# Attention scores of the second layer from high and low parts in three reduced-precision passes, in place of fp32 products

## The chip, the cores and the metric

The kernel runs on one core of one Trainium2 chip. The metric is the device time of one execution in microseconds; the median of several executions is given. The kernel before takes 1259.91 us (three runs, 1259.74 to 1263.67).

## The reference

Two layers over x of 8 x 256 x 256. Each adds `s * g` to x, where s is an attention over the layer norm of x and g the silu of a feed-forward network over the same norm (in the second layer a mixture of 16 experts). The change lies in the second layer's attention, which is, cut down:

```python
q = (x @ wq.T).reshape(B, T, 16, 128)      # B = 8, T = 256, 16 heads of 128
k, v = ...                                  # likewise
q = apply_rope(rmsnorm(q, q_norm_w), cos, sin)
k = apply_rope(rmsnorm(k, k_norm_w), cos, sin)
scores = jnp.einsum('bhtd,bhsd->bhts', q, k) * 128 ** -0.5
scores = 50 * jnp.tanh(scores / 50)         # then the causal mask
attn = softmax(scores, axis=-1)
out = jnp.einsum('bhts,bhsd->bhtd', attn, v)
return out.transpose(...) @ wo.T
```

## The kernel before

The program is written engine by engine: each engine has a list of instructions in a fixed order, and they meet through counting semaphores (`wait_ge`, `then_inc`). There is no scheduler; what stands first in an engine's list runs first.

The first layer runs in the first 416 us or so, the experts of the second until about 640 us, and the second layer's attention from there to the end. The attention is 64 passes: 8 pairs of heads ("units"), and for each the 8 sequences of the batch. Pass n handles one sequence and one pair of heads, and it is a software pipeline: while PE projects queries, keys and values for pass n, it makes scores for pass n-1, mixes values for n-2 and projects the output of n-3. The function `unit_pair` of each engine sets the order. On PE (line 974 on) one pass is:

- `project_qk` for the two halves of the sequence (L893 to L895), twelve products of 512 columns;
- `transposes_k` (L916) and `transposes_q` (L925), four products of 128 columns each, for pass n-1;
- `project_v` (L905 to L907), twelve products of 256 columns;
- `mix1` (L948 to L950) for n-2, and `project_o` (L969 to L971) for n-3, twelve products of 256 columns;
- `scores1` (L934, L935) for n-1;
- `transposes_y` (L958) for n-2.

All projections are made "in three": both operands are split into a high part, the value written as float32r (`F32R`, an fp32 format with a shortened mantissa), and a low part, the rest, and three float32r products are summed: high x high, low x high, high x low. The helper `three` (L429 to L432) does this for one operand pair. The scores are not made so: `kT1` and `qT1` are plain fp32 tiles, and PE carries out one fp32 product as two instructions. For each of the two heads `scores1` has one product of 128 keys with 256 queries (L934) and one of the other 128 keys with the last 128 queries (L935), since the causal mask leaves nothing of the rest.

What scores need is made by two engines. ScalarE's `step` copies the two halves of the projection out of PSUM (`xs`, L1312), then the values (`v1`, L1317, which waits for `project_v`), then in `key_query` the transposed queries (`qT1`, L1335), and then runs `scores_exp` (L1293, L1295), `out_hi` (L1346) and `numerators` (L1341). VectorE's list makes the squares and their sums (L1817, L1819), the mean squares (L1824), then in `key_T` the transposed keys times `qk_scale` (`kT1`, L1829), then `heads_out1` (L1836, L1838), the sum over units (L1879), in the first 32 passes the combination of expert outputs (L1848, two instructions), in half of the passes the low part of the next weights (L1381, `bw_l`), and at last the low part of the transposed outputs (L1381, `yT1l`). POOL makes the inverse roots and the mask.

Of the kernel before, what the change touches and what calls it, by code (L numbers as in the profile page):

```python
# [23 lines left out]
F32R = mybir.dt.float32r  # L24
I32 = mybir.dt.int32
BF16 = mybir.dt.bfloat16
ALU = mybir.AluOpType
ACT = mybir.ActivationFunctionType
AX = mybir.AxisListType

P = 128
NB, T, D = 8, 256, 256
# [9 lines left out]
NU = H1 // 2  # L42
# [14 lines left out]
def build(nc, x, pack_qk, pack_vo, pack_w1, pack_w3, pack_w2, pack_attn, pack_experts, pack_shared, gate_b, q_norm, k_norm,  # L57
          rope_cosT, rope_sinT, ident_c, hadamard_c, stairs_c, tri_mul_c, q_row_c, k_rows_c, before_c, route_c, out):
    ctx = ExitStack()
    with ctx:  # L60
        def sem(name):
            return ctx.enter_context(nc.semaphore(name))

        def sb(name, shape, dt=F32, stack=ctx):
            return stack.enter_context(nc.sbuf_tensor(name, shape, dt))
# [3 lines left out]
        trio, more = six[:, 0:3, :], six[:, 3:6, :]  # L69
# [4 lines left out]
        qk_scale = sb("qk_scale", [P, H1])  # L74
# [10 lines left out]
        def region(start, end):  # L85

            at = [start]

            def put(name, shape, dt=F32):
                size = math.prod(shape[1:]) * (2 if dt == BF16 else 4)  # L90
                t = nc.alloc_sbuf_tensor_at(name, shape, dt, offset=at[0])
                at[0] += (size + 31) // 32 * 32
                assert at[0] <= end, (name, at[0], end)
                return t
            return put
# [84 lines left out]
        sbb = region(XT_END, LATE)  # L180
# [5 lines left out]
        qn = sbb("qn", [P, 2, TT, 2, E1])  # L186
        ssq, msq, rstd = sbb("ssq", [P, 2, TT, 4]), sbb("msq", [P, 2, 8]), sbb("rstd", [P, 2, 8])
        v1 = sbb("v1", [P, 4, TT, 2, E1 + 1])
        qT1, kT1 = sbb("qT1", [P, 2, 2, T]), sbb("kT1", [P, 2, 2, T])
        pT1 = sbb("pT1", [P, 2, 2, 3 * P])  # L190
        rden1 = sbb("rden1", [P, 2, TT, 2])
        y1 = sbb("y1", [P, 2, TT, 2, E1])
        yT1h, yT1l = sbb("yT1h", [P, 2, 2, T], F32R), sbb("yT1l", [P, 2, 2, T], F32R)
        sbb = region(LATE + 4 * 4096, TOP)
        yg = sbb("yg", [P, 2, TOPK, D])
        th_g = sbb("th_g", [P, TT * D])

# [38 lines left out]

        qk1_ps, v1_ps, qT1_ps, kT1_ps, s1_ps, y1_ps, yT1_ps, o1_ps = (sem(n) for n in (
            "qk1_ps", "v1_ps", "qT1_ps", "kT1_ps", "s1_ps", "y1_ps", "yT1_ps", "o1_ps"))
        xs_sb, sq_sb, v1_sb, qT1_sb, tanh1, exp1, yT1h_sb, bw_hi = (sem(n) for n in (
            "xs_sb", "sq_sb", "v1_sb", "qT1_sb", "tanh1", "exp1", "yT1h_sb", "bw_hi"))  # L240
        ssq_sb, msq_sb, rstd_sb, qn_sb, masked1 = (sem(n) for n in ("ssq_sb", "msq_sb", "rstd_sb", "qn_sb", "masked1"))
        kT1_sb, rden1_sb, y1_sb, yT1l_sb, acc1, bw_lo = (sem(n) for n in (
            "kT1_sb", "rden1_sb", "y1_sb", "yT1l_sb", "acc1", "bw_lo"))

        sh_hi, sh_lo, tile_rows, tables_made, experts_loaded = (sem(n) for n in (
            "sh_hi", "sh_lo", "tile_rows", "tables_made", "experts_loaded"))
# [12 lines left out]
        def after(eng, s, value):  # L259

            if isinstance(value, int) and value <= 0:
                return
            eng.wait_ge(s, value)
# [163 lines left out]
        def _(pe):  # L427
# [358 lines left out]
            t = NB - 1  # L786
# [98 lines left out]
            s_b = trio[:, 0:2, :]  # L885
            y_b = more[:, 0:2, :]

            def project_qk(n, i, tt):
                b, par = i % NB, (i // NB) % 2
                w = [v[:, 0:1024].rearrange("p (k c) -> p k c", k=KD) for v in bw[par]]  # L890
                c = slice(b * T + tt * P, b * T + (tt + 1) * P)
                for k in range(KD):
                    pe.matmul(banks[tt][:, :], xT1h[:, k, c], w[0][:, k, :], start=k == 0, stop=False)  # L893
                    pe.matmul(banks[tt][:, :], xT1l[:, k, c], w[0][:, k, :], start=False, stop=False)  # L894
                    last = pe.matmul(banks[tt][:, :], xT1h[:, k, c], w[1][:, k, :], start=False, stop=k == KD - 1)  # L895
                last.then_inc(qk1_ps, 1)
# [30 lines left out]

            def scores1(n, i):
                r = i % 2
                pe.wait_ge(qT1_sb, n + 1)  # L930
                pe.wait_ge(kT1_sb, n + 1)
                after(pe, tanh1, n)
                for h in range(2):
                    pe.matmul(s_b[:, 0, h * T:(h + 1) * T], kT1[:, r, h, 0:P], qT1[:, r, h, :], start=True, stop=True)  # L934
                    last = pe.matmul(s_b[:, 1, h * P:(h + 1) * P], kT1[:, r, h, P:T], qT1[:, r, h, P:T],  # L935
                                     start=True, stop=True)
                last.then_inc(s1_ps, 1)

            def mix1(n, i):
# [34 lines left out]
            def unit_pair(w, first):  # L974
                for i in range(2 * NB):
                    n = 2 * NB * w + i
                    if i % NB == 0:
                        pe.wait_ge(bw_lo, 4 * (2 * w + i // NB + 1))
                    after(pe, v1_sb, n)
                    project_qk(n, i, 0)  # L980
                    after(pe, acc1, n - 3)
                    if first and i == 1:
                        pe.wait_ge(y2_sb, NS + NTILE)
                    project_qk(n, i, 1)
                    if not first or i >= 1:
                        if not first or i >= 3:
                            pe.wait_ge(yT1l_sb, n - 2)
                        transposes_k(n - 1, i - 1)
                        transposes_q(n - 1, i - 1)
                    pe.wait_ge(xs_sb, 2 * n + 1)  # L990
                    project_v(n, i)
                    if not first or i >= 2:
                        mix1(n - 2, i - 2)
                    pe.wait_ge(xs_sb, 2 * n + 2)
                    if not first or i >= 3:
                        project_o(n - 3, i - 3)
                    if not first or i >= 1:
                        scores1(n - 1, i - 1)
                    if (not first or i >= 2) and n < NU * NB - 1:
                        pe.wait_ge(qT1_sb, n)  # L1000
                        transposes_y(n - 2, i - 2)

            unit_pair(0, True)
# [2 lines left out]
            n = NU * NB  # L1006
            transposes_k(n - 1, -1)
            transposes_q(n - 1, -1)
            scores1(n - 1, -1)
            transposes_y(n - 3, -3)  # L1010
            mix1(n - 2, -2)
# [13 lines left out]
        def _(act):  # L1025
# [182 lines left out]
            t = NB - 1  # L1208
# [96 lines left out]
            def step(n, i, first, last_unit, next_unit, final):  # L1305
                def live(lag):
                    return not first or i >= lag
                for tt in range(TT):
                    act.wait_ge(qk1_ps, 2 * n + tt + 1)
                    if tt == 0:  # L1310
                        after(act, qT1_ps, n - 1)
                    act.activation(xs[:, i % 2, tt, :, :, :].rearrange("p s h e -> p (s h e)"), banks[tt][:, :],  # L1312
                                   ACT.Copy).then_inc(xs_sb, 1)
                act.wait_ge(v1_ps, n + 1)
                if first and i == 0:
                    act.wait_ge(pow_made, N_POW + 7)
                act.activation(v1[:, i % 4, :, :, 0:E1], banks[0][:, :].rearrange("p (t h e) -> p t h e", t=TT, h=2),  # L1317
                               ACT.Copy).then_inc(v1_sb, 1)
                if live(1):
                    key_query(n - 1, i - 1)  # L1320
                if not last_unit and 3 <= i % NB < 7:
                    unit_hi(next_unit, (i // NB + 1) % 2, i % NB - 3)
                if final and i < NB:
                    gate_tanh_out(i)
                if live(1):
                    scores_exp(n - 1, i - 1)
                if n < NU * NB - 1:
                    if live(2):
                        out_hi(n - 2, i - 2)
                    if live(1):  # L1330
                        numerators(n - 1, i - 1)

            def key_query(n, i):
                act.wait_ge(qT1_ps, n + 1)
                act.activation(qT1[:, i % 2, :, :].rearrange("p h t -> p (h t)"), trio[:, 2, :], ACT.Copy)\  # L1335
                   .then_inc(qT1_sb, 1)

            def numerators(n, i):
                act.wait_ge(tanh1, n + 1)
# [17 lines left out]
            unit_pair(NU // 2 - 1, False, True)  # L1357

            n = NU * NB
            key_query(n - 1, -1)  # L1360
            numerators(n - 2, -2)
            scores_exp(n - 1, -1)
            out_hi(n - 3, -3)
# [6 lines left out]
        def _(dve):  # L1370
# [6 lines left out]
            def f32(ap):  # L1377
                return ap.bitcast(F32)

            def lo(out, full, hi):  # L1380
                return dve.tensor_tensor(out=out, in0=full, in1=f32(hi), op=ALU.subtract)  # L1381
# [322 lines left out]
            t = NB - 1  # L1704
# [120 lines left out]
                                  scalar1=1.0 / E1, scalar2=RMS_EPS, op0=ALU.mult, op1=ALU.add).then_inc(msq_sb, 1)  # L1825

            def key_T(n, i, unit):
                dve.wait_ge(kT1_ps, n + 1)
                dve.tensor_tensor(out=kT1[:, i % 2, :, :], in0=more[:, 2, :].rearrange("p (h t) -> p h t", h=2),  # L1829
                                  in1=qk_scale[:, bass.ds(2 * unit, 2)].unsqueeze(2).to_broadcast([P, 2, T]),  # L1830
                                  op=ALU.mult).then_inc(kT1_sb, 1)

            def heads_out1(n, i):
                dve.wait_ge(y1_ps, n + 1)
# [82 lines left out]
            n = NU * NB  # L1917
# [261 lines left out]
```

## Time and profile before

| what | value |
|---|---|
| median of three runs | 1259.91 us |
| profiled execution: its own time | 1262.89 us |
| profiled execution: span from first to last instruction | 1261.1 us |
| mean granted TensorE clock | 0.996 |
| PE busy | 1217.7 us (97%) |
| PE weight loads busy | 1072.9 us (85%) |
| VectorE busy | 848.5 us (67%) |
| ScalarE busy | 602.7 us (48%) |
| POOL busy | 499.1 us (40%) |

The profile is of one execution. Busy times are sums of instruction records; PE's records overlap, because a product's record stays open while its results drain, so the time that a product costs is read from one start to the next, not from its record. A record of ScalarE or VectorE, too, is longer than the distance at which the next instruction of that engine can start.

### The profile page before, as it was taken

The numbers are of one execution on the slowest core, as the hardware profiler recorded it, in microseconds if no ns is written. First come the engines' busy times: TensorE is split into PE (matmuls) and PEld (weight loads), VectorE is DVE, ScalarE is ACT, GpSimd is POOL, SyncE is SP. The second block draws the span as 40 slices with busy tenths as digits, with TensorE's granted clock in tenths as the row PEclk, the third lists the DMA queues.
The fourth block names the chain that finished last, engine by engine and source line by source line (L and its number), as shares of the span: only waits on it lengthen the run. The fifth ranks groups of instructions, "written<-read, shape, count | busy, mean of one in ns | idle before, by whom it ended". The sixth has DMA issues, their size and how long they took to land.

```text
span 1261.1 us, 26966 instructions
## 1 busy us (share of the span) xinstructions
PE 1217.7 (97%) x10122; PEld 1072.9 (85%) x10122; DVE 848.5 (67%) x1706; ACT 602.7 (48%) x1353; POOL 499.1 (40%) x489
## 2 busy tenths in 40 slices
PE   5999999999998999999989999999999999999997
PEld 4788888888887777777779999999999999999996
DVE  5646776676677444344458878787886766777686
ACT  3434434433443455555545455454555545555543
POOL 2121433433424300000057767767764444444443
PEclk9999999999999999999999999999999999999999
DMA  6764325415129433333221201101110100000001
GB/s 221 287 227 160 125 74 189 156 48 185 52 77 360 157 106 105 105 102 109 80 101 30 63 26 60 34 27 59 33 61 1 34 1 1 1 2 1 1 26 43
DMA packets 62847, 111.29 MB, mean 88 GB/s; under 512 B 6912, under 2 KB 35456, under 8 KB 61184
## 3 DMA queue, kind: packets, MB, share of 16 engines
q1 hardware_dynamic: 56576, 92.77, 20.9%
q0 software_dynamic: 6144, 16.79, 4.2%
q8 instruction: 84, 1.38, 0.5%
q14 instruction: 43, 0.35, 0.1%
HBM read 49.37 MB, written 60.16 MB: 87 GB/s over the span
## 4 chain that ended last, share of the span: by engine, by line
PE 87%; DVE 7%; issue 2%; DMA 2%; ACT 1%; POOL 1%; SPq 0%; POOLq 0%; DVEq 0%
PE bank L816 8%; PE six L833 6%; PE bank L895 4%; PE bank L893 4%; PE bank L894 4%; PE six L934 4%; PE bank L430 4%; PE bank L432 3%; PE bank L431 3%; PE bank L971 2%; PE bank L969 2%; PE bank L970 2%; PE bank L906 2%; PE bank L905 2%; PE bank L907 2%; PE six L935 2%
## 5 line engine op out<-in xcount | busy, mean ns | idle before, releaser
L1817 DVE TENSOR_TENSOR sq<-xs 128x512 f32<-128x512 f32 x128 | 131.0, 1024 | 39.3 <-ACT xs L1312 39.3
L2037 POOL TENSOR_TENSOR rstd<-msq,half_pow 128x8 f32<-128x8 f32 x64 | 106.0, 1657 | 95.7 <-DVE msq L1824 93.9
L1293 ACT ACTIVATE pT<-six,rstd 128x256 f32<-128x256 f32 x128 | 60.8, 475 | 169.0 <-PE six L935 169.0
L2049 POOL TENSOR_TENSOR pT<-pT,tri_mul 128x512 f32<-128x512 f32 x64 | 82.0, 1281 | 142.6 <-ACT pT L1341 142.6
L816 PE MATMUL bank<-experts,xT 128*128 x316 | 109.5, 469 | 0.8 <-ACT xT L1237 0.8
L1964 POOL TENSOR_TENSOR hid_l<-hid,hid_h 128x256 fp32r<-128x256 f32 x64 | 48.4, 757 | 147.3 <-ACT hid_h L1070 147.2
L893 PE MATMUL bank<-bw_h,xT1h 128*128 128x512 f32 x256 | 105.6, 413 | 0.8 <-ACT v L1317 0.8
L1381 DVE TENSOR_TENSOR yT1l<-six,yT1h 128x512 fp32r<-128x512 f32 x64 | 44.3, 692 | 84.6 <-ACT yT1h L1346 84.6
L895 PE MATMUL bank<-bw_l,xT1h 128*128 128x512 f32 x256 | 100.3, 392 | 0.0
L894 PE MATMUL bank<-bw_h,xT1l 128*128 128x512 f32 x256 | 100.0, 390 | 0.0
L2040 POOL TENSOR_TENSOR qn<-xs,rstd 128x256 f32<-128x256 f32 x128 | 91.6, 737 | 5.0
L1819 DVE TENSOR_REDUCE ssq<-sq 128x4 f32<-128x512 f32 x128 | 87.8, 686 | 4.4
L1317 ACT ACTIVATE v<-bank 128x512 f32<-128x512 f32 x64 | 38.3, 598 | 108.7 <-PE bank L907 108.7
L1312 ACT ACTIVATE xs<-bank 128x512 f32<-128x512 f32 x128 | 78.0, 609 | 11.7 <-PE bank L895 4.4
L2075 POOL MEMSET v<- 128x16 f32 x1 | 0.1, 130 | 210.4 <-PE six L833 210.4
L833 PE MATMUL six<-experts,zT 128*128 x316 | 81.5, 380 | 1.2 <-DVE zT L1761 1.2
L2069 POOL DMA_INDIRECT yg<-cells_scratch,slots_all x64 | 75.2, 1176 | 14.9 <-issue 14.9
L934 PE MATMUL six<-qT,kT 128*128 128x256 f32 x256 | 76.5, 380 | 2.8 <-ACT qT L1335 1.9
L969 PE MATMUL bank<-bw_h,yT1h 128*128 128x256 f32 x256 | 76.9, 300 | 2.2 <-DVE yT1l L1381 2.1
L430 PE MATMUL bank<-xT0h,w_h 128*128 128x256 f32 x256 | 76.0, 297 | 1.4 <-DVE w_l L1573 1.4
L905 PE MATMUL bank<-bw_h,xT1h 128*128 128x256 f32 x256 | 77.3, 302 | 0.0
L1765 DVE TENSOR_TENSOR u<-bank,h 128x176 f32<-128x176 f32 x79 | 27.0, 341 | 70.7 <-ACT h L1228 70.7
(295 smaller groups left out, 3913.5 us busy)
## 6 DMA issues: line engine op xcount, KB each, us to landing
cells_scratch<-zeros SPq DMA_DIRECT2D x8, 4352.0 KB
xg<-cells_scratch SPq DMA_DIRECT2D x79, 128.0 KB, 2.1
cells_scratch<-y SPq DMA_DIRECT2D x79, 128.0 KB, 1.7
experts<-pack_experts_dram SPq DMA_DIRECT2D x16, 608.0 KB
raw<-pack_attn_dram SPq DMA_DIRECT2D x8, 1024.0 KB, 5.0
w_full<-pack_w_dram SPq DMA_DIRECT2D x2, 1024.0 KB, 10.5
out_dram<-x_all SPq DMA_DIRECT2D x8, 256.0 KB, 2.1
xT_scratch<-xT1h_c SPq DMA_DIRECT2D x7, 256.0 KB, 2.1
```

The source lines that it names most:

```text
L430: pe.matmul(o, wh, mh, start=first, stop=False)
L816: last = pe.matmul(banks[j % 2][:, 0:2 * HE], xT[:, j % 2, k, :], weights(e, k * 2 * HE, 2 * HE), start=k == 0, stop=k == KD - 1)
L833: last = pe.matmul(six[:, 4 + r, 0:D], zT[:, r, c, :], w, start=c == 0, stop=c == 1)
L893: pe.matmul(banks[tt][:, :], xT1h[:, k, c], w[0][:, k, :], start=k == 0, stop=False)
L894: pe.matmul(banks[tt][:, :], xT1l[:, k, c], w[0][:, k, :], start=False, stop=False)
L895: last = pe.matmul(banks[tt][:, :], xT1h[:, k, c], w[1][:, k, :], start=False, stop=k == KD - 1)
L905: pe.matmul(o[:, tt, :], xT1h[:, k, c], w[0][:, k, :], start=k == 0, stop=False)
L934: pe.matmul(s_b[:, 0, h * T:(h + 1) * T], kT1[:, r, h, 0:P], qT1[:, r, h, :], start=True, stop=True)
L969: pe.matmul(o[:, tt, :], yT1h[:, r, h, c], w[0][:, h, :], start=h == 0, stop=False)
L1817: dve.tensor_tensor(out=sq[:, tt, :], in0=x_qk, in1=x_qk, op=ALU.mult).then_inc(sq_sb, 1)
L2037: pool.tensor_tensor(out=rstd[:, r, :], in0=msq[:, r, :], in1=half_pow[:], op=ALU.pow).then_inc(rstd_sb, 1)
L2040: last = pool.tensor_tensor(out=qn[:, r, tt, :, :], in0=xs[:, r, tt, 0, :, :], in1=rstd[:, r, 4 * tt:4 * tt + 2].unsqueeze(2).to_broadcast ...
```

## The change

High and low parts of the transposed queries and of the scaled transposed keys take the place of `qT1` and `kT1`. ScalarE writes the keys' high part, `kT1h`, in two instructions of 256 columns with the scale as a per-partition operand, and then the queries' high part. VectorE takes the high part from the scaled keys with two `scalar_tensor_tensor` (`kT1l`), and from the queries with one `tensor_tensor` (`qT1l`). `scores1` calls `three` for each of its four products, so that it has twelve float32r instructions where it had eight. The semaphores `qT1_sb` and `kT1_sb` become `qkT1h_sb` (high parts, two counts for each pass) and `qkT1l_sb` (low parts).

```diff
             def scores1(n, i):
                 r = i % 2
-                pe.wait_ge(qT1_sb, n + 1)
-                pe.wait_ge(kT1_sb, n + 1)
+                pe.wait_ge(qkT1l_sb, 2 * n + 2)
                 after(pe, tanh1, n)
                 for h in range(2):
-                    pe.matmul(s_b[:, 0, h * T:(h + 1) * T], kT1[:, r, h, 0:P], qT1[:, r, h, :], start=True, stop=True)
-                    last = pe.matmul(s_b[:, 1, h * P:(h + 1) * P], kT1[:, r, h, P:T], qT1[:, r, h, P:T],
-                                     start=True, stop=True)
+                    three(s_b[:, 0, h * T:(h + 1) * T], kT1h[:, r, h, 0:P], kT1l[:, r, h, 0:P],
+                          qT1h[:, r, h, :], qT1l[:, r, h, :], True, True)
+                    last = three(s_b[:, 1, h * P:(h + 1) * P], kT1h[:, r, h, P:T], kT1l[:, r, h, P:T],
+                                 qT1h[:, r, h, P:T], qT1l[:, r, h, P:T], True, True)
                 last.then_inc(s1_ps, 1)
...
-            def key_query(n, i):
+            def key_query(n, i, unit):
+                act.wait_ge(kT1_ps, n + 1)
+                for h in range(2):
+                    last = act.activation(kT1h[:, i % 2, h, :], more[:, 2, h * T:(h + 1) * T], ACT.Copy,
+                                          scale=qk_scale[:, 2 * unit + h:2 * unit + h + 1])
+                last.then_inc(qkT1h_sb, 1)
                 act.wait_ge(qT1_ps, n + 1)
-                act.activation(qT1[:, i % 2, :, :].rearrange("p h t -> p (h t)"), trio[:, 2, :], ACT.Copy)\
-                   .then_inc(qT1_sb, 1)
+                act.activation(qT1h[:, i % 2, :, :].rearrange("p h t -> p (h t)"), trio[:, 2, :], ACT.Copy)\
+                   .then_inc(qkT1h_sb, 1)
...
             def key_T(n, i, unit):
-                dve.wait_ge(kT1_ps, n + 1)
-                dve.tensor_tensor(out=kT1[:, i % 2, :, :], in0=more[:, 2, :].rearrange("p (h t) -> p h t", h=2),
-                                  in1=qk_scale[:, bass.ds(2 * unit, 2)].unsqueeze(2).to_broadcast([P, 2, T]),
-                                  op=ALU.mult).then_inc(kT1_sb, 1)
+                dve.wait_ge(qkT1h_sb, 2 * n + 1)
+                for h in range(2):
+                    last = dve.scalar_tensor_tensor(out=kT1l[:, i % 2, h, :], in0=more[:, 2, h * T:(h + 1) * T],
+                                                    scalar=qk_scale[:, 2 * unit + h:2 * unit + h + 1],
+                                                    in1=f32(kT1h[:, i % 2, h, :]), op0=ALU.mult, op1=ALU.subtract)
+                last.then_inc(qkT1l_sb, 1)
+                dve.wait_ge(qkT1h_sb, 2 * n + 2)
+                lo(qT1l[:, i % 2, :, :].rearrange("p h t -> p (h t)"), trio[:, 2, :],
+                   qT1h[:, i % 2, :, :].rearrange("p h t -> p (h t)")).then_inc(qkT1l_sb, 1)
```

The rest of the diff declares the four new tiles, two of them in a region that held free space, renames the semaphores, and passes the unit's number to `key_query`.

The new order on ScalarE, in one pass of the attention between the copies of the projection and the scores' tanh. Before (xs and v the copies out of PSUM, qT the transposed queries, pT the scores):

```order
L1312 ACTIVATE xs<-bank 128x512 x2
L1317 ACTIVATE v_161<-bank 128x4x128
L1335 ACTIVATE qT_162<-six 128x512
L1293 ACTIVATE pT_164<-six,rstd 128x256
L1295 ACTIVATE pT_164<-six,rstd 128x128
```

And now, ScalarE at the same place of the changed program (kT1h and qT1h the high parts):

```order
L1313 ACTIVATE xs<-bank 128x512 x2
L1318 ACTIVATE v_161<-bank 128x4x128
L1337 ACTIVATE kT1h<-six,qk_scale 128x256 x2
L1341 ACTIVATE qT1h<-six 128x512
L1294 ACTIVATE pT_164<-six,rstd 128x256
```

Two instructions for the keys stand between the copy of the values and that of the queries.

VectorE in the same pass, before (msq the mean squares, kT the scaled keys, rden and y the normalised outputs, s_acc the sum over units, g the experts' combination):

```order
L1824 TENSOR_SCALAR msq<-ssq 128x8
L1829 TENSOR_TENSOR kT_163<-six,qk_scale 128x512
L1836 RECIPROCAL rden_165<-six 128x4
L1838 TENSOR_TENSOR y_166<-six,rden_165 128x512
L1879 TENSOR_TENSOR s_acc<-bank,s_acc 128x512
L1848 SCALAR_TENSOR_TENSOR g_138<-yg,prob_all,g_138 128x256 x2
```

And now:

```order
L1830 TENSOR_SCALAR msq<-ssq 128x8
L1836 SCALAR_TENSOR_TENSOR kT1l<-six,qk_scale,kT1h 128x256 x2
L1387 TENSOR_TENSOR qT1l<-six,qT1h 128x512
L1847 RECIPROCAL rden_165<-six 128x4
L1849 TENSOR_TENSOR y_166<-six,rden_165 128x512
L1890 TENSOR_TENSOR s_acc<-bank,s_acc 128x512
```

One instruction became three, all of them ahead of what `heads_out1` does, and all of them behind ScalarE's.

PE at the scores, now (six is the PSUM tile; before, the same place held L934, L935, L934, L935, each of them two instructions on the engine):

```order
L972 MATMUL bank<-bw_l,yT1h 128x256
L431 MATMUL six<-qT1h,kT1h 128x256
L432 MATMUL six<-qT1h,kT1l 128x256
L433 MATMUL six<-qT1l,kT1h 128x256
L431 MATMUL six<-qT1h,kT1h 128x128
L432 MATMUL six<-qT1h,kT1l 128x128
L433 MATMUL six<-qT1l,kT1h 128x128
```

These six come twice, once for each head.

## Rows read from the trace of the kernel before

**Rows 1.** Page: busy time, share of the span and instructions of each engine.

```profile
PE 1217.7 (97%) x10122; PEld 1072.9 (85%) x10122; DVE 848.5 (67%) x1706; ACT 602.7 (48%) x1353; POOL 499.1 (40%) x489
```

**Rows 2.** Busy time by stretch: PE, PEld, DVE, ACT, POOL, clock, DMA.

```profile
660.00:1235.00 575.00, 575.00 (x4089) 536.21 (x4089) 446.83 (x706) 304.61 (x639) 333.32 (x301) 1.00 0.08 26
```

**Rows 3.** Groups by line, weight loads, fp32 and float32r: shapes, count; busy, mean ns; idle.

```profile
L935 PEld LDWEIGHTS six<-qT,kT 128*128 128x128 f32 x256 | 48.6, 190 | 6.7
L907 PEld LDWEIGHTS bank<-bw_l,xT1h 128*128 128x128 f32 x256 | 48.5, 189 | 0.0
```

**Rows 4.** Timeline, PE, one pass: start, length in us, instruction, how many merged.

```profile
1006.26 0.28 PE L905 MATMUL bank<-bw_h,xT1h 128*128 128x256 f32 x1
...
1006.97 0.28 PE L905 MATMUL bank<-bw_h,xT1h 128*128 128x256 f32 x1
...
1010.11 0.59 PE L934 MATMUL six<-qT,kT 128*128 128x256 f32 x2
1010.54 0.38 PE L935 MATMUL six<-qT,kT 128*128 128x128 f32 x2
...
1011.41 0.60 PE L958 MATMUL six<-ident,y 128*128 128x128 f32 x4
```

**Rows 5.** Timeline, PE's weight loads after the last transposes of that pass.

```profile
1011.74 0.19 PEld L893 LDWEIGHTS bank<-bw_h,xT1h 128*128 128x128 f32 x1
1011.85 0.19 PEld L894 LDWEIGHTS bank<-bw_h,xT1l 128*128 128x128 f32 x1
```

**Rows 6.** Timeline, ScalarE, the same pass.

```profile
1007.53 0.60 ACT L1317 ACTIVATE v<-bank 128x512 f32<-128x512 f32 x1 [1.70 <-PE bank L907]
1008.03 0.59 ACT L1335 ACTIVATE qT<-six 128x512 f32<-128x512 f32 x1
1011.61 0.48 ACT L1293 ACTIVATE pT<-six,rstd 128x256 f32<-128x256 f32 x1 [2.99 <-PE six L935]
1011.99 0.36 ACT L1295 ACTIVATE pT<-six,rstd 128x128 f32<-128x128 f32 x1
```

**Rows 7.** Timeline, VectorE, the same pass.

```profile
1008.61 0.17 DVE L1824 TENSOR_SCALAR msq<-ssq 128x8 f32<-128x8 f32 x1
1008.69 0.68 DVE L1829 TENSOR_TENSOR kT<-six,qk_scale 128x512 f32<-128x512 f32 x1
```

**Rows 8.** Groups by line, ScalarE and VectorE, the nearest relatives of the new instructions.

```profile
L1237 ACT ACTIVATE xT<-six 128x256 f32<-128x256 f32 x79 | 30.3, 384 | 0.5 <-PE six L806 0.5
L1381 DVE TENSOR_TENSOR yT1l<-six,yT1h 128x512 fp32r<-128x512 f32 x64 | 44.3, 692 | 84.6 <-ACT yT1h L1346 84.6
L1449 DVE SCALAR_TENSOR_TENSOR th<-th,bank 128x256 f32<-128x256 f32 x64 | 26.5, 415 | 43.2 <-ACT th L1065 43.0
L1848 DVE SCALAR_TENSOR_TENSOR g<-yg,prob_all,g 128x256 f32<-128x256 f32 x64 | 42.4, 663 | 3.9 <-DMA yg<-cells_scratch,slots_all 2.7
```

**Rows 9.** Timeline, VectorE in the first layer: two instructions of 256 columns.

```profile
204.36 0.42 DVE L1453 TENSOR_TENSOR hid<-bank,th 128x256 f32<-128x256 f32 x1
204.71 0.20 DVE L1459 RECIPROCAL rden<-six 128x8 f32<-128x8 f32 x1
```

**Rows 10.** Timeline: a tile of VectorE ends and PE, which waited for it, starts.

```profile
655.20 0.68 DVE L1829 TENSOR_TENSOR kT<-six,qk_scale 128x512 f32<-128x512 f32 x1
656.11 0.30 PEld L934 LDWEIGHTS six<-qT,kT 128*128 128x128 f32 x2 [1.03 <-issue]
...
1250.21 0.69 DVE L1381 TENSOR_TENSOR yT1l<-six,yT1h 128x512 fp32r<-128x512 f32 x1 [0.38 <-ACT yT1h L1346]
1250.95 0.19 PEld L969 LDWEIGHTS bank<-bw_h,yT1h 128*128 128x128 f32 x1 [0.26 <-DVE yT1l L1381]
```

**Rows 11.** Timeline, VectorE, its fullest kind of pass: the last instruction, and idle ahead of it.

```profile
745.72 0.69 DVE L1381 TENSOR_TENSOR yT1l<-six,yT1h 128x512 fp32r<-128x512 f32 x1 [0.61 <-ACT yT1h L1346]
```

**Rows 12.** Timeline, VectorE to PE and ScalarE at the last pass.

```profile
1242.47 0.60 ACT L1335 ACTIVATE qT<-six 128x512 f32<-128x512 f32 x1
1243.12 0.30 PEld L934 LDWEIGHTS six<-qT,kT 128*128 128x128 f32 x2 [0.93 <-ACT qT L1335]
```

More of the change, by code:

```diff
@@ L188, in build @@
         v1 = sbb("v1", [P, 4, TT, 2, E1 + 1])
-        qT1, kT1 = sbb("qT1", [P, 2, 2, T]), sbb("kT1", [P, 2, 2, T])
+        qT1h, kT1h = sbb("qT1h", [P, 2, 2, T], F32R), sbb("kT1h", [P, 2, 2, T], F32R)
         pT1 = sbb("pT1", [P, 2, 2, 3 * P])
@@ L194, in build @@
         sbb = region(LATE + 4 * 4096, TOP)
+        qT1l, kT1l = sbb("qT1l", [P, 2, 2, T], F32R), sbb("kT1l", [P, 2, 2, T], F32R)
         yg = sbb("yg", [P, 2, TOPK, D])
@@ L238, in build @@
             "qk1_ps", "v1_ps", "qT1_ps", "kT1_ps", "s1_ps", "y1_ps", "yT1_ps", "o1_ps"))
-        xs_sb, sq_sb, v1_sb, qT1_sb, tanh1, exp1, yT1h_sb, bw_hi = (sem(n) for n in (
-            "xs_sb", "sq_sb", "v1_sb", "qT1_sb", "tanh1", "exp1", "yT1h_sb", "bw_hi"))
+        xs_sb, sq_sb, v1_sb, qkT1h_sb, tanh1, exp1, yT1h_sb, bw_hi = (sem(n) for n in (
+            "xs_sb", "sq_sb", "v1_sb", "qkT1h_sb", "tanh1", "exp1", "yT1h_sb", "bw_hi"))
         ssq_sb, msq_sb, rstd_sb, qn_sb, masked1 = (sem(n) for n in ("ssq_sb", "msq_sb", "rstd_sb", "qn_sb", "masked1"))
-        kT1_sb, rden1_sb, y1_sb, yT1l_sb, acc1, bw_lo = (sem(n) for n in (
-            "kT1_sb", "rden1_sb", "y1_sb", "yT1l_sb", "acc1", "bw_lo"))
+        qkT1l_sb, rden1_sb, y1_sb, yT1l_sb, acc1, bw_lo = (sem(n) for n in (
+            "qkT1l_sb", "rden1_sb", "y1_sb", "yT1l_sb", "acc1", "bw_lo"))
         sh_hi, sh_lo, tile_rows, tables_made, experts_loaded = (sem(n) for n in (
@@ L999, in unit_pair @@
                     if (not first or i >= 2) and n < NU * NB - 1:
-                        pe.wait_ge(qT1_sb, n)
+                        pe.wait_ge(qkT1l_sb, 2 * n)
                         transposes_y(n - 2, i - 2)
@@ L1319, in step @@
                 if live(1):
-                    key_query(n - 1, i - 1)
+                    key_query(n - 1, i - 1, (n - 1) // NB)
                 if not last_unit and 3 <= i % NB < 7:
@@ L1359, in _ @@
             n = NU * NB
-            key_query(n - 1, -1)
+            key_query(n - 1, -1, NU - 1)
             numerators(n - 2, -2)
```

## The prediction

> **What bounds the kernel now.** I read the page first: PE is busy for 97% of the span, the other engines for 67% and less [rows 1]. Then the table by stretch, for the part in which the change lies: from 660 to 1235 us, 60 of the 64 attention passes, PE is busy in 575.00 of 575.00 us at a granted clock of 1.00 (2.4 GHz), VectorE in 447, ScalarE in 305 [rows 2]. The list of waits has no wait of PE in this stretch. So the attention takes what PE's products take, and a change there has two ways to move the time: by PE's own work, or by making PE wait where it never waited. I priced both from the timeline of one pass, from one start to the next, since PE's records overlap.
>
> **PE's own work.** The change takes 8 instructions from each pass and puts 12 in their place. What goes: from the first score product at 1010.11 to the first transpose behind them at 1011.41 are 1.30 us [rows 4]. One head is half of that, 0.65, of which the 256-column product takes 0.43 (1010.11 to 1010.54) and the 128-column one the other 0.22. What comes: six float32r instructions of 256 columns and six of 128. The first kind stands in this very pass: L905 at 1006.26 and L905 again at 1006.97 are six starts apart (two rounds of L905, L906, L907), 0.71 us, so 0.118 each [rows 4]. Six of them cost 0.71, where fp32 took 0.86.
>
> No float32r product under 256 columns is in this trace, so the 128-column kind is bounded. Each product loads its own 128 columns of weights. Behind the last transposes the load for L893 begins at 1011.74 and the next, which follows once L893 is under way, at 1011.85 [rows 5]: a float32r load takes 0.11 us before its product can run. A 256-column product hides that; one of 128 columns is over in half the time and has to wait for the next load. From below it could cost half of 0.118, if loads were no limit; from above 0.22, what the fp32 product of this size takes. I take 0.11, by the load, the nearest row. Six cost 0.66, where fp32 took 0.44. Together 0.71 + 0.66 = 1.37 against 1.30: **0.07 more for each pass, 64 x 0.07 = 4.5 us**. The part with 256 columns gains, the part with 128 loses more.
>
> The Trainium skill (TensorE: Matmul & The Clock Gate, section on weight-path perf modes) says that a fast weight load is used for 128 weights if the input type is not FP32. If that held for float32r, the load would not limit the small products, which is the third rival below. The groups by line speak against it: a float32r load has a record of 189 ns and an fp32 load one of 190 [rows 3].
>
> **The wait.** The high and low parts are made in a chain that starts only when PE has finished `project_v`, because ScalarE's list has the copy of the values first. In the pass that I read, that copy starts at 1007.53 and the next instruction at 1008.03 [rows 6]. Now follow the new list:
> - the keys' high part, two instructions of 256 columns with a per-partition scale. The nearest row has the same shape and the same kind of scale: L1293 takes 0.48, and L1295 starts 0.38 behind it [rows 6]. So they start at 1008.03 and 1008.41, and the second ends at 1008.89;
> - the queries' high part starts at 1008.79 and, with the 0.59 of today's copy, ends at 1009.38;
> - VectorE has been free since the mean squares at 1008.61 (today the keys start at 1008.69 [rows 7]) and now waits until 1008.89. Its two instructions of 256 columns with one operand in PSUM are nearest to L1449 with 0.42 [rows 8], and such an instruction lets the next one start after 0.35 [rows 9]: starts at 1008.89 and 1009.24;
> - the queries' low part starts at 1009.59, its input ready, and takes 0.69 like the low part of the outputs [rows 8]: it ends at 1010.28.
>
> Then PE has to notice. Where it waited for VectorE, the load began 0.23 after the tile's end (655.88 to 656.11) and 0.05 after it (1250.90 to 1250.95) [rows 10]; the product follows 0.11 behind its load. That is 0.16 to 0.34; I take 0.25, and the scores start at 1010.53. Today they start at 1010.11. So PE waits 0.42 us in each pass, and no slack can absorb it, because each pass's chain starts from PE's own `project_v`. **63 passes x 0.42 = 26.5 us.**
>
> Bounds: with the plain copy of 256 columns on ScalarE (0.384 [rows 8]; it would let the next start after about 0.28, as the 0.60 copy does after 0.50) the second key part ends at 1008.70, and with 0.16 for PE the wait is 0.14, 9 us in all. From above, VectorE's two could be as slow as L1848, which has the same operation, the same 256 columns and a per-partition scalar, but all operands in SBUF: 0.66 [rows 8]; then the low part ends at 1010.90, PE starts 0.34 later, and the wait is 1.13, 71 us. I stay near L1449 because the new ones read PSUM as it does.
>
> **What is queued behind.** On VectorE `heads_out1` comes later by about a microsecond; its consumer `transposes_y` stands behind the scores, which come later too. VectorE's extra 0.84 in a pass (two of 0.42 and one of 0.69 for one of 0.68) meets a pass that is 0.49 longer, and in its fullest passes VectorE idles 0.61 ahead of `yT1l` [rows 11]: I price this at nothing; were that cover gone, PE would wait at `transposes_k`, which needs `yT1l`. ScalarE's extra 0.95 falls into the 2.99 in which it waits for the scores [rows 6]: nothing. No DMA moves.
>
> **The last pass** has nothing to hide the chain. Today ScalarE's query copy starts at 1242.47 and PE's load at 1243.12 [rows 12]. In its place now: the keys end at 1242.47 + 0.38 + 0.48 = 1243.33, VectorE ends 0.70 + 0.69 later, PE's load follows 0.14 behind that, at 1244.86: 1.7 us.
>
> **Sum.** 26.5 + 4.5 + 1.7 = 32.7. The profiled execution took 1262.89, 1.8 over its span of 1261.1 and 3.0 over the median; it would become 1295.6. Taken from the median, 1259.9 + 32.7 gives **1292.6 us**, 2.6% slower. This case's own range is 1273 (wait 0.14) to 1310 (wait 0.7).
>
> **Rivals.**
> - *Small products at the fp32 price.* If a 128-column float32r product took 0.22, six would cost 0.66 more in each pass than I take: 42 us, 1335. For it: the trace has none so small. Against: nothing in the load takes that long. Chance 0.15.
> - *VectorE's two instructions as slow as L1848.* 71 us in place of 26.5: 1337. Against: L1449 and every other VectorE instruction on PSUM run at one speed. Chance 0.07.
> - *Faster: the loads never bind.* If a small product takes half of the 0.118 of a large one, six cost 0.36, the scores 0.71 + 0.36 = 1.07, and each pass has 0.23 less work, 15 us. With the shortest wait (9 us) and a tail as short that gives about 1255, with my wait 1273. It decides where the wait is under 0.23. For it: no row shows a small float32r product waiting for its load; against it: the 0.11 of the load. Chance 0.10, of which 0.05 is faster. The Trainium skill (FP8 and Floating Point Precision, TensorE Precision Notes) counts true FP32 as four passes; by that count three passes take three quarters, 0.98, and some 6 us more would go.
> - *No wait.* If the chain ended before 1010.11, only the 4.5 and the tail would stay: about 1266. Even my lower bound has the chain 0.14 late. Chance 0.04.
>
> **How the numbers follow.** The forecast has what is left, 0.64. The range takes in its own 1273 to 1310, the first rival and the third with a middling wait: 1266 to 1338; left out are the faster and unchanged ends of the third and fourth, and what the first two rivals make together with a longer wait. A measurement of this kernel can tell about 0.3%, 3.8 us, from no change. Faster: 0.05, from the third rival. Same: 0.05, the third with a wait of about 0.23 and the lowest end of the fourth. Slower: 0.90.
>
> **What would show it.** In the profile after, PE should have a wait at the scores of about 0.4 us in each pass, released by VectorE's low part of the queries; L431 to L433 with 128 columns should start 0.11 apart and with 256 columns 0.118; ScalarE's two key instructions should start behind the copy of the values. I am wrong if PE's busy share in the attention stays whole, if small products start 0.06 or 0.22 apart, or if the wait is released by something else.

## The result, and the profile after

The changed kernel takes **1298.51 us** (median of 4 runs, 1298.49 to 1298.60) where the kernel before takes 1259.97 (4 runs): a ratio of 1.0299 (95% interval 1.0280 to 1.0318). It is 38.5 us slower; 32.7 had been forecast. The profiled spans are 1261.1 and 1296.7 us.

The page after, busy time and instructions, which answers to [rows 1]:

```profile
PE 1239.4 (96%) x10378; PEld 1085.9 (84%) x10378; DVE 882.2 (68%) x1834; ACT 649.0 (50%) x1481; POOL 484.6 (37%) x489
```

The busy shares hardly tell the two kernels apart. What tells them apart is the table by stretch, which answers to [rows 2]: from 660 to 1200 us PE is busy in 531.61 of 540.00 us, where nothing was left before.

```profile
660.00:1200.00 540.00, 531.61 (x3861) 489.98 (x3861) 426.71 (x738) 312.47 (x680) 290.32 (x273) 1.00 0.08 26
```

The list of PE's waits from 660 to 1270 us (engine, tile, line waited for; us in total, times, longest) is empty before and now has a single line:

```profile
PE six L431 <- DVE qT1l L1387: 9.5, 60, 0.2
```

All 60 passes of that stretch wait, and all for the same tile. The 0.2 us is what is left of a wait between records that overlap (the record of the product ahead runs 0.28 us while the next can start after 0.118), so the price is read from starts. The timeline of one pass after, the chain of [rows 6, 7] in its new form, all engines (start, length, engine, line, operation, idle ahead of it):

```profile
1049.07 0.60 ACT L1318 ACTIVATE v<-bank 128x512 f32<-128x512 f32 x1 [1.71 <-PE bank L908]
1049.57 0.83 ACT L1337 ACTIVATE kT1h<-six,qk_scale 128x256 fp32r<-128x256 f32 x2
1050.28 0.61 ACT L1341 ACTIVATE qT1h<-six 128x512 fp32r<-128x512 f32 x1
1050.43 0.88 DVE L1836 SCALAR_TENSOR_TENSOR kT1l<-six,qk_scale,kT1h 128x256 fp32r<-128x256 f32 x2 [0.16 <-ACT kT1h L1337]
1051.22 0.68 DVE L1387 TENSOR_TENSOR qT1l<-six,qT1h 128x512 fp32r<-128x512 f32 x1
1051.53 0.28 PE L972 MATMUL bank<-bw_l,yT1h 128*128 128x256 f32 x1
1051.96 0.19 PEld L431 LDWEIGHTS six<-qT1h,kT1h 128*128 128x128 f32 x1 [0.37 <-DVE qT1l L1387]
1052.07 0.19 PEld L432 LDWEIGHTS six<-qT1h,kT1l 128*128 128x128 f32 x1
1052.42 0.19 PEld L432 LDWEIGHTS six<-qT1h,kT1l 128*128 128x128 f32 x1
1052.53 0.19 PEld L433 LDWEIGHTS six<-qT1l,kT1h 128*128 128x128 f32 x1
1052.64 0.19 PEld L431 LDWEIGHTS six<-qT1h,kT1h 128*128 128x128 f32 x1
```

The values' copy comes first, then two keys, the queries, VectorE's two, and at 1051.90 the end of `qT1l`; 0.06 later PE loads. PE's product ahead (L972) would have let the scores go at 1051.53 + 0.118 = 1051.65; they go with the second load at 1052.07: 0.42 us. The last three rows are the loads of the second and third small product (128 columns) of the first head and of the second head's first large one (256 columns): they start 0.11 apart. The products behind these loads, on PE's own timeline:

```profile
1052.42 0.22 PE L431 MATMUL six<-qT1h,kT1h 128*128 128x128 f32 x1
1052.48 0.28 PE L432 MATMUL six<-qT1h,kT1l 128*128 128x128 f32 x1
1052.60 0.27 PE L433 MATMUL six<-qT1l,kT1h 128*128 128x128 f32 x1
1052.70 0.33 PE L431 MATMUL six<-qT1h,kT1h 128*128 128x256 f32 x1
1052.87 0.28 PE L432 MATMUL six<-qT1h,kT1l 128*128 128x256 f32 x1
```

Their starts are not evenly spaced. The first small one is followed after 0.06, the other two after 0.12 and 0.10 (0.11 each by the medians), and the large one behind them after 0.17 in place of 0.118: what the first small product seems to save is paid there. A whole head, from 1052.70 to the transposes at 1053.39, takes 0.69.

**Where the time went.** From starts on the timeline: a steady pass is 9.56 us before and 10.08 after (medians; 10.07 by the mean), and the 60 passes from the second scores to the 62nd make 30.2 us of the 35.6 between the spans. From the first attention projection to the second scores it is 21.07 before and 26.55 after: **5.5 us, of which the prediction had about 1**. From the 62nd scores to the end it is 31.03 and 33.36, 2.3 more. The profile of before reached its first projection 2.4 us later (635.07 and 632.67) with nothing changed ahead of it; 30.2 + 5.5 + 2.3 - 2.4 = 35.6; without it the spans would differ by 38.0, about as the medians do.

The start, on PE's timeline after, first and second pass:

```profile
646.70 0.55 PE L431 MATMUL six<-qT1h,kT1h 128*128 128x256 f32 x1 [3.02 <-DVE qT1l L1387]
647.05 0.41 PE L432 MATMUL six<-qT1h,kT1l 128*128 128x256 f32 x1
647.27 0.41 PE L433 MATMUL six<-qT1l,kT1h 128*128 128x256 f32 x1
...
649.29 0.73 PE L894 MATMUL bank<-bw_h,xT1h 128*128 128x512 f32 x1
...
659.21 0.35 PE L431 MATMUL six<-qT1h,kT1h 128*128 128x256 f32 x1 [1.63 <-issue]
```

and the table by stretch after (the third number from the right is the granted clock):

```profile
646.70:650.00 3.30, 3.30 (x14) 3.20 (x15) 0.96 (x2) 0.47 (x2) 0.72 (x1) 0.50 0.00 0
650.00:654.00 4.00, 4.00 (x15) 3.11 (x14) 1.14 (x2) 2.36 (x7) 2.00 (x2) 0.64 0.00 0
```

Before, PE's timeline at the same two places:

```profile
647.32 0.67 PE L934 MATMUL six<-qT,kT 128*128 128x256 f32 x2 [1.22 <-ACT qT L1335]
...
656.14 0.67 PE L934 MATMUL six<-qT,kT 128*128 128x256 f32 x2 [0.87 <-DVE kT L1829]
```

and its table by stretch there:

```profile
647.00:650.00 3.00, 2.68 (x14) 2.39 (x15) 1.42 (x2) 1.32 (x5) 2.65 (x3) 1.00 0.15 44
```

Two things add up. The gaps are longer, 3.02 for 1.22 and 1.63 for 0.87: 2.6 us. (The view names no releaser for the 1.63, but `qT1l` ends at 659.11 there and PE's load begins at 659.18.) And behind the gap of 3.02 the granted clock is 0.50, the level of 1.2 GHz; products of 256 columns then start 0.21 apart in place of 0.118. The 12 products of the scores took 2.59 us (646.70 to 649.29), where the last pass, at full clock, needs 1.43, and the next 8 of 512 columns 3.4 (0.427 apart) in place of 1.8: 2.8 us.

### The profile page after: what moved, and what is told of

It reads as the page before. It is cut to its first block, busy times and chain, and to the rows that moved or that the text cites. A ratio compares the mean times of both kernels' runs of the same rounds, so it can differ in the third digit from the quotient of the medians.

```text
span 1296.7 us, 27733 instructions
## 1 busy us (share of the span) xinstructions
PE 1239.4 (96%) x10378; PEld 1085.9 (84%) x10378; DVE 882.2 (68%) x1834; ACT 649.0 (50%) x1481; POOL 484.6 (37%) x489
## 4 chain that ended last, share of the span: by engine, by line
PE 73%; DVE 16%; ACT 5%; issue 4%; DMA 1%; POOL 0%; DVEq 0%; ACTq 0%; POOLq 0%; SPq 0%
PE bank L817 8%; PE six L834 6%; PE bank L894 5%; PE bank L895 5%; PE bank L896 4%; DVE kT1l L1836 4%; ACT kT1h L1337 4%; PE bank L431 3%; PE six L431 3%; DVE qT1l L1387 3%; PE bank L433 3%; PE bank L432 3%; PE bank L908 2%; PE six L432 2%; PE bank L906 2%
## 5 line engine op out<-in xcount | busy, mean ns | idle before, releaser
L431 PE MATMUL six<-qT1h,kT1h 128*128 128x256 f32 (+1 forms) x256 | 75.0, 293 | 17.1 <-DVE qT1l L1387 15.5
L2051 POOL TENSOR_TENSOR qn<-xs,rstd 128x256 f32<-128x256 f32 x128 | 76.6, 619 | 5.0
```

The costliest lines, as they stand in the source:

```text
L431: pe.matmul(o, wh, mh, start=first, stop=False)
```

## The experiments

The theory: most of the loss is the wait for parts that are made late, a little is PE's own work, and the rest is the same late parts at the start, with the clock behind them. All rows of the table are worked out from starts on PE's timelines; times and steady passes are medians. The diffs below are shortened.

| run | time, us | ratio to before, interval | steady pass | first projection to second scores | 62nd scores to end |
|---|---|---|---|---|---|
| before | 1259.97 | | 9.56 | 21.07 | 31.03 |
| after | 1298.51 | 1.0280 to 1.0318 | 10.08 | 26.55 | 33.36 |
| e1 | 1293.56 | 1.0235 to 1.0300 | 10.00 | 25.23 | 33.24 |
| e2 | 1277.03 | 1.0104 to 1.0154 | 9.80 | 21.69 | 33.90 |
| e3 | 1266.75 | 1.0038 to 1.0067 | 9.63 | 19.08 | 34.71 |
| e4 | 1302.31 | 1.0304 to 1.0358 | 10.15 | 25.30 | 34.88 |
| e5 | 1255.63 | 0.9954 to 0.9980 | 9.43 | 19.24 | 34.14 |
| e6 | 1254.82 | 0.9943 to 0.9970 | 9.44 | 19.22 | 33.63 |
| e7 | 1259.96 | 0.9990 to 1.0008 | 9.56 | 18.58 | 32.04 |
| e8 | 1298.43 | 1.0279 to 1.0317 | 10.08 | 23.62 | 34.47 |
| e9 | 1294.26 | 1.0245 to 1.0283 | 10.08 | 19.71 | 33.81 |
| e10 (after again) | 1297.35 | 1.0283 to 1.0311 | 10.08 | 26.62 | 33.33 |
| e11 (e8 again) | 1295.74 | 1.0274 to 1.0306 | 10.08 | 23.65 | 33.36 |
| e12 (e9 again) | 1292.12 | 1.0238 to 1.0266 | 10.06 | 19.07 | 34.52 |

**e1: the wait without the new products.**

```diff
-   three(s_b[...256 columns...], kT1h, kT1l, qT1h, qT1l, True, True)
-   last = three(s_b[...128 columns...], kT1h, kT1l, qT1h, qT1l, True, True)
+   pe.matmul(s_b[...256 columns...], kT1h as fp32, qT1h as fp32, ...)
+   last = pe.matmul(s_b[...128 columns...], kT1h as fp32, qT1h as fp32, ...)
```

> The scores are made as fp32 products again, from the high parts alone; all parts are still made and waited for, so the low parts are left out of the result. Theory (the time went into PE's wait for the chain, 0.42 in a pass, and little into the products): only the products' 0.09 in a pass comes back, 5 to 6 us, so about 1293, with PE still waiting some 0.42 at the scores in each pass. Rival (the float32r products of 128 columns are what costs): about 1262 to 1268.

As the theory said, 1293.56. The pass is 10.00: 0.44 over before with PE's old work, so the wait alone is 0.44 of the 0.52, and the products the other 0.08.

**e2: ScalarE's copies for the scores ahead of the values' copy.**

```diff
+                if live(1):
+                    key_query(n - 1, i - 1, (n - 1) // NB)
                 act.wait_ge(v1_ps, n + 1)
...
-                if live(1):
-                    key_query(n - 1, i - 1, (n - 1) // NB)
```

> ScalarE makes the high parts before it copies the values, so the chain no longer starts at the end of project_v; VectorE's list is as it was, with the low parts behind the mean squares. Theory (the order of the chain is the cost): VectorE starts at its mean squares, 8.69 in the pass that the prediction reads, ends 0.79 + 0.68 later, PE's first score at about 10.33 against 10.11: the wait falls from 0.42 to about 0.2, 63 x 0.2 = 13 us less, about 1285. Rival (the added work of ScalarE and VectorE is the cost, wherever it stands): unchanged, 1298.

1277.03, faster than the theory had it. The wait falls to 0.15 (pass 9.80, less 9.56 and the products' 0.08); it is too short for the list of PE's waits, which is empty here. The rest is the start, which the expectation still lacked: 21.69 in place of 26.55, with a first gap of 1.21 in place of 3.02. The high parts are now early (queries' high part at 1051.60 in the pass with scores at 1055.33); what is late is VectorE, whose two keys follow the squares:

```profile
1051.60 0.61 ACT L1341 ACTIVATE qT1h<-six 128x512 fp32r<-128x512 f32 x1
1053.81 0.87 DVE L1836 SCALAR_TENSOR_TENSOR kT1l<-six,qk_scale,kT1h 128x256 fp32r<-128x256 f32 x2
1054.60 0.68 DVE L1387 TENSOR_TENSOR qT1l<-six,qT1h 128x512 fp32r<-128x512 f32 x1
1055.33 0.19 PEld L431 LDWEIGHTS six<-qT1h,kT1h 128*128 128x128 f32 x1
```

VectorE does not idle ahead of the keys here (no bracket), so it no longer waits for ScalarE: the chain's late link has moved from one engine's list to the next.

**e3: e2, and VectorE's low parts between the two squares.**

```diff
                     squares(n, i, 0)
+                    if live(1):
+                        key_T(n - 1, i - 1, 2 * w + (i - 1) // NB)
                     squares(n, i, 1)
                     mean_squares(n, i)
-                    if live(1):
-                        key_T(n - 1, i - 1, 2 * w + (i - 1) // NB)
```

> As the run before, and VectorE makes the low parts between the squares of the first half and those of the second. Theory: PE's wait at the scores is gone in the steady passes, 26 us less and 1 to 4 us less at the start: 1268 to 1271, what is left over the kernel before being the products' 0.09 in a pass, the first passes and the last. Rival (added work is the cost): about 1298, or a wait of the same size at the transposes or the mixing of values, since mean squares and what hangs on them come 1.4 us later.

1266.75, a little under the range expected. The wait is gone. The list of PE's waits from 660 to 1225 us is empty again, which by itself would not show it (e2's is empty too), but by the starts the first score product follows the product ahead after 0.12, where the changed kernel has 0.43 (1051.53 to 1051.96 above) and its load of 0.11 on top:

```profile
1055.67 0.28 PE L972 MATMUL bank<-bw_l,yT1h 128*128 128x256 f32 x1
1055.79 0.28 PE L431 MATMUL six<-qT1h,kT1h 128*128 128x256 f32 x1
```

The pass is 9.63: 0.07 over before, the products alone. The start takes 19.08, 7.5 less than in the changed kernel, where 1 to 4 were expected. What stays is the end, 34.71: PE now waits for the normalised queries too, and the clock is down behind it. PE's timeline of e3, last pass, the lines with a wait:

```profile
1242.45 0.76 PE L926 MATMUL six<-ident,qn 128*128 128x128 f32 x4 [1.73 <-POOL qn L2051]
1244.62 0.58 PE L431 MATMUL six<-qT1h,kT1h 128*128 128x256 f32 x1 [1.41 <-DVE qT1l L1387]
```

and its table by stretch:

```profile
1244.60:1247.20 2.60, 2.58 (x12) 2.58 (x13) 0.00 (x0) 0.00 (x0) 1.27 (x1) 0.50 0.00 0
```

**e4: the small products widened to 256 columns.**

```diff
-   last = three(s_b[:, 1, h * P:(h + 1) * P], ..., qT1h[:, r, h, P:T], qT1l[:, r, h, P:T], True, True)
+   last = three(s_b[:, 1, h * T:(h + 1) * T], ..., qT1h[:, r, h, :], qT1l[:, r, h, :], True, True)
```

> The products of 128 columns get 256: the second half of the keys meets all queries, and the tanh reads the same columns as before, from another place in the bank. Theory (a product of 128 columns is paced by its own load of weights, 0.11): twice the columns cost almost nothing, 6 x 0.008 = 0.05 in a pass, 3 us, about 1301. Rival (it is paced by its columns, some 0.06): 6 x 0.06 = 0.35 in a pass, 22 us, about 1320.

1302.31, a pass of 10.15: six products with twice the columns cost 0.07 more, 0.012 each. PE's timeline of e4 has the widened ones (here the second head's) 0.118 apart, against the 0.11 of the loads of the small ones above:

```profile
1054.23 0.28 PE L431 MATMUL six<-qT1h,kT1h 128*128 128x256 f32 x1
1054.35 0.28 PE L432 MATMUL six<-qT1h,kT1l 128*128 128x256 f32 x1
1054.47 0.29 PE L433 MATMUL six<-qT1l,kT1h 128*128 128x256 f32 x1
```

Twice the columns cost a tenth more time: the load sets the pace of the small ones.

**e5, e6: three passes only where they pay.** e3's order; the 128-column products are fp32 again, from tiles kT1f and qT1f that ScalarE copies as well. e6 also puts `key_T` behind the mean squares in the last pass.

```diff
     three(s_b[...256 columns...], kT1h[:, r, h, :], kT1l[:, r, h, :], ...)
-    last = three(s_b[...128 columns...], kT1h[:, r, h, P:T], kT1l[:, r, h, P:T], ...)
+    last = pe.matmul(s_b[...128 columns...], kT1f[:, r, h, :], qT1f[:, r, h, :], start=True, stop=True)
```

> The order of e3 (ScalarE's copies for the scores ahead of the values' copy, VectorE's two low parts between the two squares), and three passes only for the two 256-column products of a pass; the two 128-column products are fp32 again, from two small fp32 tiles that ScalarE copies as well (three more small copies a pass). Theory (an fp32 product costs 0.43 at 256 columns and 0.22 at 128, three passes 0.354 and 0.33): the products take 2 x 0.354 + 2 x 0.22 = 1.15 in place of 1.30, a pass 9.41 in place of 9.56, 63 x 0.15 = 9.5 us less than before; the start of the attention 1 to 1.5 us less than before as in e3, its last passes some 3.5 us more as in e3: 1252 to 1254 us. Rival (ScalarE's three extra copies make the parts late again, or another wait takes what the products give): 1260 or more, with a wait of TensorE at the scores in each pass.

> As e5, but in the last pass of all VectorE does its two squares and the mean squares first and the low parts behind them, as in the kernel before. Theory (in the tail of e3 the early low parts make the normalised queries late by about 1.4 us): 1.4 us less than e5, some 1251 us. Rival (the tail is bounded by the low parts themselves, wherever they stand): within 0.5 us of e5.

e5 takes 1255.63 and e6 1254.82: **both are faster than the kernel before**, e5 by 0.2 to 0.5% and e6 by 0.3 to 0.6%. Both fall short of their expectations, e5 by 1.6 us and e6 by 3.8: the pass is 9.43 (e6: 9.44), 0.13 under before where 0.15 was expected, with no wait at the scores. PE's timeline of e5, from one head:

```profile
1050.43 0.28 PE L432 MATMUL six<-qT1h,kT1l 128*128 128x256 f32 x1
1050.55 0.28 PE L433 MATMUL six<-qT1l,kT1h 128*128 128x256 f32 x1
1050.67 0.38 PE L936 MATMUL six<-qT1f,kT1f 128*128 128x128 f32 x2
1050.89 0.60 PE L959 MATMUL six<-ident,y 128*128 128x128 f32 x4
```

The fp32 product (two instructions) takes 0.22, three small float32r products 0.33. e6 was to be 1.4 less than e5 and is 0.8 less by medians, with intervals that overlap. In its trace the end is 0.5 shorter: the normalised queries are no longer late (PE waits 1.69 at the last scores in e5 and 2.95 in e6, but in e6 no longer for `qn` ahead of them), so the order in the last pass moves the wait more than it removes it.

**e7: the order alone, on the kernel before.** The moves of e2 and e3, with the fp32 products.

```diff
+                if live(1):
+                    key_query(n - 1, i - 1)
...
                     squares(n, i, 0)
+                    if live(1): key_T(...)
                     squares(n, i, 1)
```

> The kernel before, with the same moves as in e3: the copies of queries and keys ahead of the values' copy on ScalarE, the keys' scaling between the two squares on VectorE. Theory (TensorE is saturated at 9.56 us a pass there and waits for nothing at the scores): no gain in the steady passes, 1258 to 1262 us. Rival (the order by itself gives what e3 gave back against the change): 1255 or less.

1259.96, ratio 0.9999 (0.9990 to 1.0008). The order gives nothing where PE is full (pass 9.56, as before): what e3 regains in the steady passes is the change's own wait, and what e5 and e6 gain there is the large products' work. At the two ends the order does act on the kernel before as well: in e7's trace the start is 2.5 us shorter (18.58 for 21.07), 0.5 of which is gone by the sixth scores, and the end is 1.0 longer. The times do not resolve what is left.

**e8, e11: the clock at the start.** 22 idle products in the first gap of the changed kernel.

```diff
+                    if first and i == 1:
+                        for _ in range(22):
+                            pe.matmul(s_b[:, 0, 0:T], xT1h[:, 0, 0:P], bw[0][0][:, 0:T], start=True, stop=True)
                     if not first or i >= 1:
                         scores1(n - 1, i - 1)
```

> The changed kernel with 22 idle products (256 columns, into a bank that the scores overwrite) ahead of TensorE's wait for the scores of the first pass, so that TensorE is busy for about 2.6 of the 3.0 us in which it stood idle there; the scores themselves start no earlier. Theory (that gap is followed by a granted clock of 0.50, which makes the 12 products of the scores take 2.59 in place of 1.37 us and the 8 products behind them 3.4 in place of 1.8 us): without the gap the clock stays at 1.00 and some 2.8 us come back, 1295.5 to 1296.5 us in place of 1298.5. Rival (the clock falls there whatever TensorE does, or the gaps alone are the loss): 1298 or more, products 0.21 us apart behind the wait as before.

> e8 once more, beside the changed kernel on one chip. Theory (the clock's 2.8 us of the start do come back; e8's own profile had a late start in the first 26 us of the program and a half clock in its last passes, both of them differing from run to run): 1.5 to 3 us below e10. Rival (what the fill saves at the start is lost elsewhere each time, as by the half clock in the last passes): within 0.7 us of e10, with 0.50 behind the 2.8 us gap of the last pass again.

> The changed kernel itself once more, timed beside e11 and e12 on one chip: 1298 to 1299 us by both theories, with the start of the attention at some 26.5 us from first projection to second scores and a granted clock of 0.50 behind the 3.0 us gap.

The timeline of e11 and its table by stretch show the clock's part as expected: behind the fill the wait is 0.29, products follow 0.118 apart, the clock stays at 1.00, and the start takes 23.65 in place of 26.62, 3.0 us less though the scores start no earlier.

```profile
643.35 2.80 PE L1000 MATMUL six<-bw_h,xT1h 128*128 128x256 f32 x22
646.44 0.39 PE L431 MATMUL six<-qT1h,kT1h 128*128 128x256 f32 x1 [0.29 <-DVE qT1l L1390]
646.66 0.28 PE L432 MATMUL six<-qT1h,kT1l 128*128 128x256 f32 x1
646.78 0.28 PE L433 MATMUL six<-qT1l,kT1h 128*128 128x256 f32 x1
```

```profile
646.70:650.00 3.30, 3.30 (x21) 2.92 (x21) 0.79 (x2) 1.90 (x5) 0.54 (x1) 1.00 0.00 0
```

In the times it is weaker. e8 did not differ from the changed kernel (1298.43), against the theory. Its profile lost what the start had given at two other places: it reached the first projection at 635.56, 2.9 us later than after with nothing changed ahead of it, and its last pass fell to half clock. e11, beside e10 on one chip, is 1.6 us faster by medians (1295.74 and 1297.35) and 3.2 by spans (1293.4 and 1296.6), but the intervals overlap. So the 2.8 us are shown in the traces, and not resolved by the times.

**e9, e12: the start's order.** e3's moves for n <= 2 alone; all later passes are the changed kernel's.

> The changed kernel with e3's order in its first two passes with scores alone; all later passes keep their wait of 0.42 us. Theory (the start's loss comes from the same late parts as the steady wait, which there leave TensorE without other work): first projection to second scores some 19 to 20 us as in e3 in place of 26.5, about 7 us back, 1291 to 1292.5 us. Rival (the start's loss is of another cause, such as later weights or the expert work still running): 1297 or more.

> e9 once more, beside the changed kernel on one chip. Theory (late parts make the start's loss; some of it goes to the last passes' half clock and to the return to the late order): 4 to 7 us below e10, first projection to second scores 19 to 20.5 us again. Rival (e9's profile was a lucky one): within 2 us of e10.

e9 gave 1294.26, 4.2 under the changed kernel and short of the 7 that its expectation named; e12 gave 1292.12 (1291.74 to 1292.94), 5.2 under e10, with intervals apart. The start is 19.71 and 19.07 us, the first wait 0.28. Of e12's 7.5 us against e10, 0.6 is given back on the way back to the late order (from the second to the sixth scores 40.80 us in e12, 40.25 in e10) and 1.2 in the last passes, by half clock. That the start's loss comes from the late parts is shown; taking them early is worth some 5 us of time. Not all of the 7.5 us is the change's loss: the same order shortens the start of the kernel before by 2.5 (e7).

## Why the prediction was right, and where it fell short

- **The bound.** Right: PE was full, and the time moved by PE's work and PE's wait alone. VectorE's extra 33.7 us and ScalarE's extra 46.3 us of busy time cost nothing beside that; e3 has the same parts and no wait.
- **The wait, 0.42 a pass.** Right, link by link: counted from the first key on ScalarE, VectorE started after 0.86 (0.86 predicted), the queries' low part after 1.65 (1.56), it ended after 2.33 (2.25), PE's product ran after 2.50 (2.50). Two small errors cancel: VectorE's instructions follow each other after 0.395, not 0.35, and PE followed `qT1l` by 0.17, not 0.25. e1 prices it at 0.44.
- **The products, 0.07 a pass.** Right: 0.08 (after less e1), 0.07 (e3 less before). The Trainium skill (TensorE: Matmul & The Clock Gate, weight-path perf modes) has a fast weight load for 128 weights of an input type that is not FP32; no run here shows one for float32r: the loads pace the small products at 0.11. The Trainium skill (FP8 and Floating Point Precision, TensorE Precision Notes) counts four passes for true FP32. Three quarters of the fp32 time, which the prediction worked out from that count, is not what three float32r passes need here: they took 0.354 of 0.43 at 256 columns, and 0.33 of 0.22 at 128. The sign that it named, small products 0.11 apart, holds for their loads and for two of three starts; the first is followed after 0.06, which it had named as a sign of being wrong, and yet the price holds, because the 0.05 is paid at the next large product.
- **Queued behind, nothing.** Right: from 660 to 1270 us the list of PE's waits has nothing but `qT1l`, and the wait by e1 (0.44) and the products by e3 (0.07) make up 0.51 of the 0.52 of a pass.
- **The last pass, 1.7.** Right in size: 62nd scores to the end grew by 2.3, less 0.5 for a steady pass, is 1.8.
- **What failed: the step 63 passes x 0.42**, because it counts the first two passes as steady ones. There PE has no products of earlier passes to put between `project_v` and the scores (`mix1` joins in the second pass with scores, `project_o` in the third), so the chain shows almost whole, as the prediction itself argued for the last pass. The first gaps grew by 1.80 and 0.76 and the clock took 2.8 more: 5.5 us where the step had 0.8. With 5.5 for 0.8 the forecast's 32.7 becomes 37.4, against 38.5 between the medians and 38.0 between the spans without the late start.
- **The rivals.** A small product at 0.22, a VectorE as slow as L1848 (0.66; they took 0.48, the next following after 0.395), loads that never bind and a chain in time: none occurred.

## What to carry to other kernels

Replacing one instruction by three cheaper ones is two questions: whether the smallest shape still hides its weight load (here 256 columns do and 128 do not: 0.118 and 0.11 us), and when the new inputs are ready in the order in which each engine works. Price a chain that is hidden in the steady state a second time for the first and last passes, where what hides it is missing. Where parts come late, move their making up in each engine's list, one engine after the other, and keep the new form only for the shapes that gain.

## What was not expected of the hardware

The granted clock behind a gap was not the same each time. Behind 3.02 us of waiting in the first pass with scores it fell to 0.50 in all four profiles that have this gap (after and e10, which are the same kernel, e1 and e4), at once or within the first microsecond of the products; behind 1.22 (before) it stayed at 1.00. But the wait of 2.78 to 2.79 us in the last pass, with the same instructions on both sides, was followed by 1.00 in after (the first row below, table by stretch) and by 0.56 and 0.50 in e8 (the rows of the second fence):

```profile
1278.72:1280.30 1.58, 1.58 (x14) 1.58 (x15) 0.00 (x0) 0.00 (x0) 1.01 (x1) 1.00 0.00 0
```

```profile
1278.69:1280.30 1.61, 1.61 (x8) 1.61 (x9) 0.00 (x0) 0.00 (x0) 1.00 (x1) 0.56 0.00 0
1280.30:1282.30 2.00, 2.00 (x12) 2.00 (x12) 0.00 (x0) 0.89 (x3) 0.00 (x0) 0.50 0.00 0
```

By the starts of the 12 products it stayed up in e10 and e11 too (1.43 us for them) and fell in e2, e9 and e12; behind 2.81 us, with other products, it stayed up in e1 and fell in e4. What decides it stays open. It makes 0.5 to 1.2 us in the end of a run (33.36 in after, 33.81 to 34.52 in e2, e8, e9 and e12), near the size of the difference that e6 was to show and part of the one that e8 was to show.
